# Cross-attention and a routed expert layer: contiguous query rows, a reordered stage boundary, and sixteen pages to one register load

### What is the reference?

```python
x = x + attention(_layernorm(x), ctx, ctx)     # x (16, 128, 256), ctx (16, 128, 64)
# attention: 32 query heads of 8, 8 key heads, groups of 4, softmax over 128 keys
h = _layernorm(x)
probs = softmax(h @ router_w.T)                # 32 experts
rw, sel = top_k(probs, 4); rw = rw / sum(rw)
for e in range(32):                            # gate, up: 96 x 256, down: 256 x 96
    acc += w_tok(e) * ((silu(h @ gate[e].T) * (h @ up[e].T)) @ down[e].T)
x = x + acc                                    # all fp32
```

### What was edited?

Queries: the input is also given regrouped, `x_by_group`, in the order query half, group, key head, element. SyncE loads its rows straight into `xn`, ScalarE normalises them in place, and `qrow` is laid out so that TensorE's transposes read contiguous columns.

Boundary: the matmuls that copied a quarter of the down weights to PSUM are gone, and ScalarE and VectorE read those weights from SBUF. Dummy matmuls (`keep_busy`) stand at six places of the last turns (`BUSY_AT`), and 28 instead of 8 ahead of the pages. These follow the first broadcast directly; the table's matmul comes after page one. VectorE builds the table in two parts, with the first pages' work between. Several steps of routing, the scatters and the residual add change places.

Pages: TensorE's loop covers 16 pages, with one load of up to 20 registers (12 before) for them; its first 48 pages are written out, not 40.

```diff
-DOWN_PARTS, DOWN_BANKS = 16, 4
-DOWN_AT = {(B, 6): range(0, 2), (B + 1, 2): range(2, 4)}
-DOWN_HIGH_AT = {(B, 7): range(0, 2), (B + 1, 6): range(2, 4)}
-DOWN_DONE = 2 * (DOWN_PARTS - DOWN_BANKS)
+DOWN_PARTS = 16
+DOWN_HIGH_AT = {(B, 7): range(0, 3), (B + 1, 2): range(3, 4)}
+BUSY_AT = {(B, 3): 3, (B, 4): 2, (B, 6): 2, (B + 1, 0): 3, (B + 1, 4): 2, (B + 1, 6): 3}
+TABLE_FIRST = 13
 NORMS_AT = {0: 2, UNROLL - 1: 3}
 RESULTS_FROM = FIRST_PAGES + RING + TOP_K
 SUMS_FROM = FIRST_PAGES + 2 * RING
 LAG = 4
-BUSY_FIRST, BUSY_EXPERTS = 16, 8
+BUSY_FIRST, BUSY_EXPERTS = 16, 28
...
-        qrow = sb("qrow", [P, UNROLL, KVH, 4, D, G], F32R)
+        qrow = sb("qrow", [P, UNROLL, NQ, G, QUAD, 4, D], F32R)
...
+            def load_query_rows(b):
+
+                if not b.first:
+                    sp.wait_ge(query_p.sem, query_p.at("low", b.plus(-UNROLL)))
+                alone(sp)
+                sp.dma_start(xn[:, b.slot, :], x_by_group[b.one(), :, :].rearrange("o s h -> (o s) h")).then_inc(xq_in[b.slot], 16)
...
             load_x(0)
+            load_query_rows(Idx(0, 0))
             sp.dma_start(cst[:, :], const).then_inc(const_in, 16)
             sp.dma_start(rt[:, :, :], router_t).then_inc(router_in, 16)
             load_x(1)
+            load_query_rows(Idx(0, 1))
...
+            for k in range(UNROLL):
+                load_query_rows(Idx(0, UNROLL + k))
+                blank(k * RING, RING)
+
+            def prepare(b):
+                load_query_rows(b.plus(UNROLL))
+                diagonal(b)
+
+            def prepare_and_load(b):
+                prepare(b)
+                load_weights(b)
+
+            def prepare_last(b):
                 diagonal(b)
                 load_weights(b)
-            steps_of(sp, UNROLL, B - WEIGHT_STEPS, diagonal)
-            steps_of(sp, B - WEIGHT_STEPS, B, diagonal_and_weights)
+            steps_of(sp, UNROLL, B - WEIGHT_STEPS, prepare)
+            steps_of(sp, B - WEIGHT_STEPS, B - UNROLL, prepare_and_load)
+            steps_of(sp, B - UNROLL, B, prepare_last)
...
-                    src = qrow[:, b.slot, q * QUAD:(q + 1) * QUAD, :, :, g].rearrange("p j n d -> p (j n d)")
+                    src = qrow[:, b.slot, q, g, :, :, :].rearrange("p j n d -> p (j n d)")
...
-            def down_weights_raw(k):
-
-                if k == 0:
-                    pe.wait_ge(max_taken, KVH * B)
-                    pe.wait_ge(exp_taken, KVH * B)
-                    pe.wait_ge(weights_in, 16 * (CH + 1) * WEIGHT_STEPS)
-                es = down_part(k)
-                nc.tensor.matmul(down_ps[k], ident[0:I, 0:I], dw[:, es, :].rearrange("p e n -> p (e n)"),
-                                 start=True, stop=True).then_inc(down_raw, 1)
...
                     if u == 0:
                         do(transpose_sums, b.plus(-1), 0)
                         do(sum_values, b.plus(-1), 1)
-                        do(route_rank, b.plus(-3))
                     if u == 1:
                         do(queries_for_exp, b, 1)
+                        do(route_rank, b.plus(-3))
...
-                    for k in DOWN_AT.get((b.k, u), ()):
-                        down_weights_raw(k)
+                    if (b.k, u) in BUSY_AT:
+                        if (b.k, u) == (B, 3):
+                            pe.wait_ge(max_taken, KVH * B)
+                        keep_busy(BUSY_AT[(b.k, u)], max_ps[0])
...
             pe.wait_ge(sums_copied, NQ * B)
             nc.tensor.matmul(ps[:, 6, :], ones[0:1, :], hist[0:1, 1:B + 1, :].rearrange("p b e -> p (b e)"),
                              start=True, stop=True).then_inc(hist_t, 1)
-            pe.wait_ge(own_v.sem, own_v.at("diag1", zero))
-            nc.tensor.matmul(table_ps, ones, diagonals, start=True, stop=True).then_inc(own_t, 1)
-            keep_busy(BUSY_EXPERTS, qt_ps[0])
+            keep_busy(BUSY_EXPERTS, max_ps[0])
...
-                n = min(RING, PAGES - t.k) + old
+                n = min(2 * RING, PAGES - t.k) + old
...
-                if isinstance(t.p, int) and t.k == 0:
+                if t.first and t.k == 0:
...
-                if t.k >= FIRST_PAGES and t.k % RING == 0 and live(t, PAGES):
+                if t.k >= FIRST_PAGES and t.k % (2 * RING) == 0 and live(t, PAGES):
...
-            for k in range(FIRST_PAGES + RING):
+            for k in range(FIRST_PAGES + 2 * RING):
                 expert_turn(Idx(0, k, RING))
-            steps_of(pe, FIRST_PAGES + RING, PAGES, expert_turn, RING)
+                if k == 1:
+                    pe.wait_ge(own_v.sem, own_v.at("diag1", zero))
+                    nc.tensor.matmul(table_ps, ones, diagonals, start=True, stop=True).then_inc(own_t, 1)
+            steps_of(pe, FIRST_PAGES + 2 * RING, PAGES, expert_turn, 2 * RING, RING)
...
                         do(norm2, b2, "sq")
-                        do(places, b3, "at")
                     if u == 1:
                         do(norm2, b2, "corr")
                         do(reciprocals, b1, 0)
                         do(norm2, b2, "rstd")
-                        do(places, b3, "pos")
                         do(divide, b1, 0)
                         do(norm2, b2, "shift")
-                        if b.k == B + 1:
-                            down_weights_low(0)
-                            down_weights_low(1)
+                        do(places, b3, "at")
+                    if u == 2:
+                        do(places, b3, "pos")
                     if u == 4:
                         do(reciprocals, b1, 1)
                         do(divide, b1, 1)
...
                     if u == 6:
                         do(norm2, b1, "stats")
                         do(norm2, b1, "aggr")
+                        do(norm2, b1, "ve")
                     if u == 7:
                         do(choose, b2, "idx")
-                        do(norm2, b1, "ve")
                         do(choose, b2, "hot")
...
+                if name == "fixed":
+                    nc.vector.memset(limit[:, 0:FIRST_PAGES], 0.0)
+                    op = nc.vector.tensor_copy(owner[:, 0:FIRST_PAGES], iota)
...
             dve.wait_ge(tops_kept, 2 * B)
             nc.vector.tensor_tensor(wt[:, :, :], tops[:, :, :], tops[:, :, 0:1].broadcast_to([P, B, TOP_K]), ALU.subtract).then_inc(weigh_v.sem, 1)
-            dve.wait_ge(weigh_a, 1)
-            nc.vector.reduce_sum(wsum[:, :], wt[:, :, :], AX).then_inc(weigh_v.sem, 1)
-            dve.wait_ge(weigh_v.sem, 2)
-            nc.vector.reciprocal(wsum[:, :], wsum[:, :]).then_inc(weigh_v.sem, 1)
-            dve.wait_ge(weigh_v.sem, 3)
-            nc.vector.tensor_tensor(wt[:, :, :], wt[:, :, :], wsum[:, :].unsqueeze(2).broadcast_to([P, B, TOP_K]), ALU.mult).then_inc(weigh_v.sem, 1)
-
-            dve.wait_ge(own_v.sem, own_v.at("limit", zero))
+            for name in own_v.names[:TABLE_FIRST]:
+                own(name)
+
+            def weigh():
+
+                dve.wait_ge(weigh_a, 1)
+                nc.vector.reduce_sum(wsum[:, :], wt[:, :, :], AX).then_inc(weigh_v.sem, 1)
+                dve.wait_ge(weigh_v.sem, 2)
+                nc.vector.reciprocal(wsum[:, :], wsum[:, :]).then_inc(weigh_v.sem, 1)
+                dve.wait_ge(weigh_v.sem, 3)
+                nc.vector.tensor_tensor(wt[:, :, :], wt[:, :, :], wsum[:, :].unsqueeze(2).broadcast_to([P, B, TOP_K]),
+                                        ALU.mult).then_inc(weigh_v.sem, 1)
+
+            dve.wait_ge(own_v.sem, own_v.at("fixed", zero))
...
-            for k in range(DOWN_DONE):
+            for k in range(FIRST_PAGES):
                 expert_turn(Idx(0, k, RING))
                 if k % 2 == 0:
-                    down_weights_low(DOWN_BANKS + k // 2)
-            steps_of(dve, DOWN_DONE, SUMS_FROM, expert_turn, RING)
+                    down_weights_low(k // 2)
+                if k == 2:
+                    for name in own_v.names[TABLE_FIRST:]:
+                        own(name)
+                if k == 4:
+                    weigh()
+            dve.wait_ge(own_v.sem, own_v.at("limit", zero))
+            dve.wait_ge(weigh_v.sem, weigh_v.at("weight", zero))
+            steps_of(dve, FIRST_PAGES, SUMS_FROM, expert_turn, RING)
...
-                if live(b.plus(-UNROLL)):
-                    alone(act)
-                    act.wait_ge(query_p.sem, query_p.at("low", b.plus(-UNROLL)))
                 alone(act)
-                to = xn[:, b.slot, :].rearrange("p (h d g) -> p h g d", h=KVH, d=D)
-                nc.scalar.activation(to, row_of(x2, b).rearrange("p (h g d) -> p h g d", h=KVH, d=D), ACT.Identity, bias=shift1[:, b.one()],
+                act.wait_ge(xq_in[b.slot], b.turns(16, 16))
+                alone(act)
+                nc.scalar.activation(xn[:, b.slot, :], xn[:, b.slot, :], ACT.Identity, bias=shift1[:, b.one()],
                                      scale=rstd1[:, b.one()]).then_inc(query_a.sem, 1)
 
             def high_part(b):
                 act.wait_ge(query_a.sem, query_a.at("xn", b))
```

(89 more changed lines are left out.)

### What did one profiled run look like?

How to read it: one execution, slowest core, us unless ns; L and a number is a source line. 1 busy time by engine, 2 the same in 40 slices (tenths; PEclk the granted TensorE clock), 3 DMA queues, 4 the chain that set the end, 5 groups by cost and what they waited for, 6 DMA issues and landing times.

```text
span 381.9 us, 10140 instructions
## 1 busy us (share of the span) xinstructions
PE 330.4 (87%) x2082; PEld 256.6 (67%) x2083; DVE 274.4 (72%) x1050; ACT 264.7 (69%) x737; POOL 213.7 (56%) x269
## 2 busy tenths in 40 slices
PE   0698999499999999999998639999999999999960
PEld 0475666277666677666543228999999988899850
DVE  6479898467888877877735387776665787887774
ACT  1358888388998888887763436777777766677740
POOL 2424222656565656565555532787777666776670
PEclk9989999889999999999986559999999999999985
DMA  8679400216655555541111144666776878887654
GB/s 243 161 196 345 127 9 14 71 59 182 194 178 175 157 182 161 163 169 58 57 58 58 62 131 114 193 195 180 204 207 204 275 231 276 257 242 225 159 145 157
DMA packets 43907, 61.82 MB, mean 162 GB/s; under 512 B 9427, under 2 KB 34398, under 8 KB 43872
## 3 DMA queue, kind: packets, MB, share of 16 engines
q1 hardware_dynamic: 36240, 44.37, 40.6%
q0 software_dynamic: 7632, 17.07, 12.6%
HBM read 35.83 MB, written 27.53 MB: 166 GB/s over the span
## 4 chain that ended last, share of the span: by engine, by line
PE 66%; issue 11%; DVE 9%; POOL 6%; DMA 3%; ACT 3%; SPq 1%; POOLq 0%; DVEq 0%; ACTq 0%
PE ps L655 16%; PE ps L511 7%; PE ps L486 5%; PE ps L649 5%; PE ps L521 5%; PE ps L534 5%; PE ps L676 4%; PE ps L673 3%; PE ps L661 3%; PE ps L674 3%; POOL slots L1239 3%; PE ps L543 2%; PE ps L577 2%; DMA cst<-const 2%; PE ps L558 2%
## 5 line engine op out<-in xcount | busy, mean ns | idle before, releaser
L1285 POOL DMA_INDIRECT results<-probs,dest x95 | 99.5, 1048 | 49.8 <-issue 25.6
L757 DVE TENSOR_REDUCE qrow<-ps 128x4 fp32r<-128x512 f32 x128 | 86.5, 685 | 18.7 <-PE ps L511 18.0
L1239 POOL DMA_INDIRECT slots<-slotrow,pos x64 | 64.2, 1003 | 50.0 <-ACT slotrow L1113 26.9
L1087 ACT ACTIVATE probs<-ps 128x512 f32<-128x512 f32 x128 | 74.8, 598 | 21.5 <-PE ps L521 20.9
L655 PE MATMUL ps<-guw,probs 128*128 (+1 forms) x380 | 77.5, 327 | 0.3 <-ACT probs L1187 0.3
L511 PE MATMUL ps<-scoring 128*128 128x512 f32 x128 | 60.4, 471 | 1.8 <-DVE qrow L757 1.1
L655 PEld LDWEIGHTS ps<-guw,probs 128*128 128x128 f32 x380 | 59.4, 190 | 0.5 <-ACT probs L1187 0.5
L521 PE MATMUL ps<-scoring 128*128 128x512 f32 x128 | 52.4, 412 | 0.0
L486 PEld LDWEIGHTS ps<-identr,qrow 128*128 128x128 f32 x256 | 42.8, 202 | 10.9 <-issue 6.9
L1006 DVE TENSOR_TENSOR probs<-probs,ps 128x96 f32<-128x96 f32 x95 | 24.1, 254 | 33.1 <-ACT probs L1171 30.4
L486 PE MATMUL ps<-identr,qrow 128*128 128x128 f32 x256 | 42.4, 292 | 4.5 <-POOL qrow L1220 3.5
(11 more groups left out here) (123 smaller groups left out, 616.6 us busy)
## 6 DMA issues: line engine op xcount, KB each, us to landing
krows<-slots SPq DMA_DIRECT2D x95, 132.0 KB
qrow<-results SPq DMA_DIRECT2D x15, 512.0 KB, 4.4
guw<-gate_up SPq DMA_DIRECT2D x16, 384.0 KB
slots<-cst SPq DMA_DIRECT2D x4, 1056.0 KB, 11.3
dw<-down SPq DMA_DIRECT2D x8, 384.0 KB
krows<-ctx_k SPq DMA_DIRECT2D x4, 512.0 KB, 4.7
x<-x_in_dram SPq DMA_DIRECT2D x4, 512.0 KB, 5.1
scoring<-krows SPq DMA_DIRECT2D x64, 32.0 KB, 1.9
```

The lines of the kernel that those rows point to most:

```text
L757: nc.vector.reduce_max(qrow[:, b.slot, q * QUAD:(q + 1) * QUAD, 3, 0, g], max_ps[u % 2].rearrange("p (j t) -> p j t", t=S), AX).then_inc(m ...
L1087: nc.scalar.activation(probs[:, h, :], exp_ps[h % 2], ACT.Exp, scale=SCALE).then_inc(exp_taken, 1)
L1239: nc.gpsimd.indirect_dma_start(slots, bass.IndirectOffsetOnAxis(pos[:, b.slot, k:k + 1], 0), slotrow[:, b.slot, :], None).then_inc(scatter ...
L1285: nc.gpsimd.indirect_dma_start(results, bass.IndirectOffsetOnAxis(dest[:, t.slot:t.slot + 1], 0), yout[:, t.slot, :], None, bounds_check=N ...
```

### What were the times without the change?

| | before |
|---|---|
| median of three runs | 383.32 us (383.24 to 383.86) |
| profiled execution, its own time | 383.76 us |
| its span in the profile | 381.9 us |
| TensorE matmuls busy | 330.4 us (87%) |
| VectorE busy | 274.4 us (72%) |
| ScalarE busy | 264.7 us (69%) |
| GpSimd busy | 213.7 us (56%) |
| mean granted TensorE clock | 0.931 |

### Did it help?

Change in run time: -4.5%.

| | before | after |
|---|---|---|
| median | 383.59 us (383.24 to 384.77, 4 runs) | 366.42 us (365.7 to 367.75, 4 runs) |
| profiled execution, its own time | 383.76 us | 367.11 us |
| its span | 381.9 us | 365.3 us |
| mean granted TensorE clock | 0.931 | 0.964 |

(The kernel before was run again beside the changed one, hence its second median.) The ratio is 0.9551, with a 95% interval of 0.9512 to 0.9590: 17.2 us faster. The prediction, 372.3 us with a range from 366.5 us, had the direction right and the size too small; the result lies just under its range.

The account below looks back on a forecast made before the run. TensorE was taken to bound the kernel on both sides of a boundary of short dependent steps at half clock. 383.3 - 6 (run-out) - 2.5 (table) - 3 (page loop) - 0.5 (attention) + 1 (start) = 372.3 us, range 366.5 to 378.5.

Parts of the forecast that it names:

- Attention: Attention stage: the contiguous read shortens the 858 ns normalisation on ScalarE, off TensorE's path; 0.5 us gained.
- Run-out: Last score matmul to last rank sum: raw down-weight matmuls removed 4.5 us, faster count broadcast 1, scatters 0.5; 6 us gained.
- Table: Boundary before the pages: table work and dummies leave the chain, 3.5 us, less 1 in VectorE's first pages; 2.5 us gained.
- Page loop: TensorE's page loop: of eight register loads of 0.94 us four stay, each longer with 20 values; 3 us gained.
- Start: Start of the kernel: four extra row loads ahead of and among the first inputs cost 1 us.
- Clock: Between attention and pages: dummy matmuls should hold the clock up, halving the 2.08 us count broadcast; 1 us gained.

### Why was the prediction right in direction and too small?

**The main cause.** 13.8 us of the 17.2 came before the last score matmul of the attention stage. A batch there had two bounds of nearly one size, and the change took both away. One was TensorE's own work, 10.3 us a batch, of which sixteen query transposes with a strided weight load were 1.9 us (sixteen times 118 ns). The other was a loop of 10.2 us through GpSimd: rank sums, three scatters, residual add, statistics, choice of experts, next rank sums. The last score matmul starts at 197.0 us in the kernel before. With the contiguous read alone it starts at 193.6, with everything but the contiguous read at 191.4, with the contiguous read and GpSimd's new order (one new scatter ahead of the add instead of three) at 187.3, and with the whole change at 183.2. A batch took 10.2 us with the read alone, 10.3 with everything but the read, and 9.7 with the read and GpSimd's order. The whole kernels took 382.35, 373.56 and 370.10 us, beside 384 of before; so the read is worth 7.1 us once the loop is open, and 1.7 us while it is closed.

**Attention, forecast at 0.5 us: this step failed.** It counted the contiguous query rows as a shorter normalisation on ScalarE (858 to 602 ns, which came) "off TensorE's path". The same layout also shortened the weight load of each query transpose, from 198 to 140 ns in the median, and the batch with it. TensorE was busy 114 of 120 us in that stage, so anything that shortens its instructions had to be priced there; the line of the query transposes (203 ns a load, where a transpose of contiguous data at L543 took 144) was in the same view, and was passed over. Nor did the forecast name the loop through GpSimd, which would have held the gain back to 1.7 us had the change not opened it.

**Run-out, forecast at 6 us: 5.4 us came up to the last rank sum, and its source is open.** The forecast laid 4.5 us to the removal of the raw down-weight matmuls (3.52 and 3.66 us in the chain), 1 us to a count broadcast at full clock and 0.5 us to the moved scatters. The run-out took 18.6 us before and 13.2 with the whole change. With the raw matmuls left in, it went with the granted clock: 19.4 us at a mean clock of 0.68 (the contiguous read alone), 14.9 us at 0.89 (the read with the rank sums one pair of scores later and the steps of TensorE and VectorE moved with them), 13.7 us at 1.00 (the read with GpSimd's new order). At full clock the two groups took 1.94 and 1.96 us instead of 3.71 and 3.73, and only the first, with 1.77 us, stood in the chain. With them removed it was 13.2 us even where the clock was 0.50 from 191 us on (the eight-page loop put back). So the forecast's price fits matmuls at half clock; but no run removed them alone, and why the clock fell in some run-outs and not in others is not shown. The count broadcast took 1.12 us instead of 2.07 in the trace of the changed kernel, and 2.07 in three other traces with the same boundary.

**Table, forecast at 2.5 us: this step failed too, at -1.4 us.** The steps taken out of the chain (1.22 us of table matmul, 3.09 us of dummies) did leave it. But pages can't start before the last scatters have landed. The last rank sum comes at 196.4 us, the last scatter is issued at 204.5, lands at 207.4, and the first page is there at about 210. The forecast looked at VectorE's table alone. GpSimd's last scatter now comes 8.1 us behind the last rank sum, and came 6.2 us behind it, since two scatters of the batch before stand ahead of the last four. The page still starts 1.5 us sooner after the last rank sum, but the first page takes 7.1 us instead of 4.3: half clock, the table's matmul and the rest of VectorE's table stand in it, for which the forecast had 1 us. The -1.4 us holds for this one trace. With the same boundary the stage took 18.7 us with the strided read put back and with the eight-page loop put back, where TensorE waited 0.24 us or less for the page and the clock was 1.00 in it, and 21.7 us with half the stride, where it waited 2.27 us and the clock fell to 0.50; before, it took 19.1.

**Page loop, forecast at 3 us: nothing.** The price of a load was mis-sized (1.51 us with twenty registers, 0.94 with twelve). The traces have 2.8 us less of gaps at the loads, but a page that comes 1.5 us late and smaller gaps leave 0.5 of it, and with the loop of eight put back into the changed kernel it took 366.16 us, and 366.42 with sixteen. The stretch of the pages is 1.1 us longer than before, since the rest of the change costs about 1.5 us in it.

**Start, forecast at 1 us lost: nothing lost.** The first exponent scores start at 25.9 us, and at 26.3 before; four more loads of 128 KB fit there.

**Clock.** From the last rank sum to the first page the mean granted clock was 0.51 before and 0.87 after. In the run-out the dummies are not needed for a high clock: without any there it was 1.00 with the contiguous read and GpSimd's new order. Ahead of the pages it bought little, since these wait for GpSimd's scatters and their landing: where the 28 dummies ran mostly at half clock (the eight-page loop put back), they ended as the page came, and the first page started 12.9 us behind the last rank sum, against 13.3 us in the changed kernel, where they ended 2.95 us ahead of it.

That the sum missed by only 6 us is partly luck: it was 14.3 us too low for the attention stage with its start, and 8 us too high for the table and the page loop.

What remains between 370.10 and 366.42 us, 3.7 us, was not taken apart. In the traces the last score matmul comes 4.1 us sooner (183.2 against 187.3), and the stages behind the run-out give 2 back. The batch takes 9.7 us with the rank sums at their old place and 9.6 at the new. That their place is the cause is only argued; alone, without GpSimd's order, it made the kernel slower, 387.78 us against 382.35.

### What carries over to other kernels?

Where an engine is busy nearly all of a stage, compare each of its instruction groups with its like elsewhere in the same page: a load of 203 ns beside one of 144 for the same shape is a gain that can be read off. Before crediting it, look for a second bound of the same size, a loop that goes round once per step through an engine in program order; a clean chain on the busy engine hides it. And where work leaves a chain at a stage boundary, ask what else the next stage waits for: here it was the landing of scatters. A stage boundary with idle time on TensorE also comes out differently from trace to trace, and with it the granted clock (18.7 to 21.7 us here for one boundary), so one trace of it is not enough.

### What did the runs show of the hardware?

A strided weight load of 128 columns of four-byte elements took 198 ns (median) at 16 bytes between elements, 196 ns at 8 bytes and 140 ns when contiguous. It cost the same at both strides, which I had not expected: the Trainium skill (SBUF — State Buffer, "Specifications (TRN2)") names cachelines of 16 bytes and wants two hits on each for full bandwidth, and a stride of 8 bytes has two. The measurement decides: of the three spacings only the contiguous one was fast for this load.

A register load from SBUF on TensorE's queue took 0.91 to 0.94 us in the median for mostly twelve values and 1.51 us for mostly twenty, so it is not a fixed price.

The granted clock sets what a short stage costs: the same four matmuls of 512 columns took 3.71 us with it at 0.50 and 1.94 us at 1.00. In two of four traces with the same boundary TensorE waited 2.3 and 2.95 us for the first page and the clock fell to 0.50 in that page; in the other two it waited 0.24 us or less and the clock stayed at 1.00.
